# A DLRM tower with part of its tables looked up by matmul: ten features looked up instead of eleven, the work of a chunk in ten mixed slots

## The chip, the cores and the metric

One NeuronCore of a Trainium2 chip. The metric is the device time of the whole program in microseconds.

## The reference

For 2048 samples, 26 ids each pick a row of 128 numbers out of 26 tables (ten of 12,500 rows and more, four of 1250, twelve of 1000); with the sample's dense vector these are 27 vectors. All pairwise products of them go, with the dense features, through three layers.

```python
e = jnp.stack([tbl_0[ids[:, 0]], ..., tbl_25[ids[:, 25]]], axis=1)   # [2048, 26, 128]
sd = jnp.einsum('bfd,bd->bf', e, dense)
ss = jnp.einsum('bfd,bgd->bfg', e, e)
z = jnp.concatenate([dense, sd, ss[:, iu, ju]], axis=1)              # iu, ju: upper triangle
h = jnp.concatenate([z, dense], axis=1)
h = jnp.maximum(h @ W_top1 + b_top1, 0.0)                            # 607 -> 512
h = jnp.maximum(h @ W_top2 + b_top2, 0.0)                            # 512 -> 256
y = h @ W_top3                                                       # 256 -> 1
```

All of it is in 32-bit floats.

## The kernel before, in words

The samples are taken in 8 chunks of 256, each in two halves `q` of 128. There are two ways to get a feature's vectors.

- *Gathered* (15 features, `GATHERED`): GpSimd issues one indirect DMA per feature and half (`gather`, line 224), which puts a row per sample into `rows[q]`; SyncE loads the dense vectors beside them. TensorE transposes these 16 vectors in `NT` = 4 groups of four (`transposes`, line 572) and ScalarE copies each group from PSUM into `vec` (`copy_transposes`, line 406). The gather of group `t` of the next chunk waits until this group's transposes are done.
- *Looked up* (`SMALL` = 11 features with tables of 1000 rows): the tables lie in SBUF, each as 125 partitions of 8 rows, split into a high part and a rest (`table_hi`, `table_lo`). VectorE compares the ids, broadcast to all partitions (`wanted`), with the row numbers and so makes one-hots (`onehots`, line 500). TensorE multiplies table parts by them (`look_up`, line 549). Features go in pairs (`NPAIRS` = 6, the last a single one); a pair has `CS` = 4 groups of one-hots, of which `onehot` holds two, so the third is made when TensorE has used the first. A pair has 32 matmuls of 256 columns, the single feature 16.

For each sample a small matmul then multiplies its 27 vectors by each other (`products_of`, line 586: a burst of 64 for half of a half); ScalarE copies the results into `gram` (`batch`), SyncE stores them to memory and loads them back with a pair per partition (`store_products`, line 294; `load_pairs`, line 304); `mlp` (line 605) runs the upper layers, with `h` = 0 and 1 for the halves of layer 1, 2 for layer 2 and 3 for layer 3.

The order is written out by hand on each engine and is the same on all. A start (lines 672 to 676) loads and splits the tables and looks up chunk 0. Then step `m` (line 645) has, for each half, four slots `h`: a look-up pair for chunk m+1 (in slots 0 to 3 of the first half, 0 and 2 of the second, by `PAIR_OF`), a group of transposes of the half that follows, in the second half a part of `mlp` for chunk m-1, and after every second slot a burst of products of chunk m. Steps 0, 1, 6 are written out; steps 2 to 5 are two rounds of a hardware loop over two chunks (`over_chunks`, line 212). The last step (line 657) has no look-ups: products of half 0, transposes of half 1, products of half 1, the layers of chunk 6, then layer 1 of chunk 7 in halves into the banks of the products (`layer1`, line 205), and layers 2 and 3 for all 256 samples.

Look-ups and transposes fill four PSUM banks `psT` in turn, counted by one pair of semaphores (`t_full`, `t_copied`). Ids of the looked-up features lie in a ring of `WANTED_SLOTS` = 3 pairs; SyncE loads a slot anew when the one-hots of its pair are made (`replace_wanted`, line 272), and in the start the tables behind such a load wait for it too (lines 379 to 384).

Of the kernel before, what the change touches and what calls it, by code (L numbers as in the profile page):

```python
# [6 lines left out]
SMALL = 11  # L7
# [27 lines left out]
def dlrm_tower(nc: bass.Bass, dense, ids, small_ids, tables, w_pairs, w_top1, b_top1, w_top2, b_top2, w_top3, out):  # L35
# [5 lines left out]

    fp32, fp32r, i32 = mybir.dt.float32, mybir.dt.float32r, mybir.dt.int32
# [21 lines left out]
    BATCHES = SUBGROUPS // BATCH  # L64
    KP = 125
# [3 lines left out]
    CS = KS // KC  # L69
    TILES = pair_tiles()  # L70
# [13 lines left out]
    PAIR_PLACE, T_PLACE, STEP_FILLS = {}, [], 0  # L84
    for q in range(Q):
        T_PLACE.append([])
        for h in range(SLOTS):
            if h in PAIR_OF[q]:
                PAIR_PLACE[PAIR_OF[q][h]] = STEP_FILLS
                STEP_FILLS += 1  # L90
            T_PLACE[q].append(STEP_FILLS)
            STEP_FILLS += 1
    BANKS = 4
    assert 2 * STEP_FILLS % BANKS == 0

    START_T = [2 * t for t in range(NT)]
    START_PAIR = [2 * pair + 1 if pair < NT else NT + pair for pair in range(NPAIRS)]
    START_FILLS = NT + NPAIRS
    MLP_FILLS = 4
    WANTED_SLOTS = 3  # L100

    def t_fill(m, q, t):


        if isinstance(m, int) and m == 0 and q == 0:
            return START_T[t]
        if isinstance(m, int) and m == NCHUNK - 1 and q == 1:
            return START_FILLS + STEP_FILLS * m + t
        return START_FILLS + STEP_FILLS * (m + q - 1) + T_PLACE[1 - q][t]

    def small_fill(m, pair):

        if isinstance(m, int) and m == 0:
            return START_PAIR[pair]
        return START_FILLS + STEP_FILLS * (m - 1) + PAIR_PLACE[pair]
# [13 lines left out]
    with ctx:  # L129
# [22 lines left out]
        onehot = sb("onehot", [KP, 2, KC, 2, CHUNK], fp32r)  # L152
# [40 lines left out]
        t_copied = sem("t_copied")  # L193
        gram_full = sem("gram_full")
# [60 lines left out]
        def _(sp):  # L255
# [48 lines left out]
            def load_pairs(m, q):  # L304
# [5 lines left out]
                if isinstance(m, int) and m == 0:  # L310
                    sp.wait_ge(ones_ready, 1)
                elif q is not None:
                    sp.wait_ge(last_ones_ready, 1)

                    sp.wait_ge(pairs_ready, 16 * LOADS * run)
                else:

                    sp.wait_ge(mlp_full, MLP_FILLS * (m - 1) + 2)
# [15 lines left out]

            def step(m, u):
# [11 lines left out]
                replace_wanted(m + 1, 0)  # L347
                if not first:
                    load_pairs(m - 1, None)
                for pair in (1, 2):  # L350
                    replace_wanted(m + 1, pair)
                if not near_end:
                    replace_wanted(m + 1, 3)
                refill(m, u, 1)
                if not near_end:
                    for pair in (4, 5):
                        replace_wanted(m + 1, pair)
# [18 lines left out]
            load_dense(0, 1)  # L376
            for q in range(Q):
                load_index(1, 1, q)
# [15 lines left out]
        def _(act):  # L394
# [3 lines left out]
            def copy_pair(m, u, pair):  # L398

                act.wait_ge(t_full, small_fill(m, pair) + 1)  # L400
                n = min(2, SMALL - 2 * pair)
                copy(places(u, None, G + 1 + 2 * pair, n),
                     psT[small_fill(standing(m, u), pair) % BANKS][:, 0:n * CHUNK].rearrange("d (v b) -> d v b", v=n))\
                    .then_inc(t_copied, 1)
# [12 lines left out]
            def mlp(m, h):  # L417
# [3 lines left out]
                act.wait_ge(mlp_full, MLP_FILLS * m + h + 1)  # L421
                if h < 2:
# [3 lines left out]
                    act.activation(hid1[:, 2 * h:2 * h + 2, :], layer1(m, h)[:, :, :], ACT.Relu).then_inc(mlp_copied, 1)  # L426
                if h == 2:
                    act.activation(hid2[:, 0, :], psM[0][:, 0, :], ACT.Relu, bias=b2[:, 0:1])  # L428
                    act.activation(hid2[:, 1, :], psM[0][:, 1, :], ACT.Relu, bias=b2[:, 1:2]).then_inc(mlp_copied, 1)  # L429
                if h == 3:  # L430

                    size = P if isinstance(m, int) and m == NCHUNK - 1 else CHUNK
                    for c in range(0, CHUNK, size):
                        copied = act.activation(y[:, c:c + size].rearrange("o (n s) -> o s n", s=S),
                                                psM[1][0:1, 0, c:c + size].rearrange("o (s n) -> o s n", s=S), ACT.Copy)
                    copied.then_inc(mlp_copied, 1)
                    act.wait_ge(mlp_copied, MLP_FILLS * (m + 1))
                    act.dma_start(out[bass.ds(m * CHUNK, CHUNK), :].rearrange("b o -> o b"), y).then_inc(y_stored, 16)
# [22 lines left out]
            def last_step(m, u):  # L461
                for g in range(BATCHES):
                    batch(m, u, 0, g)
                for t in range(NT):
                    copy_transposes(m, u, 1, t)
                for g in range(BATCHES):
                    batch(m, u, 1, g)
                for n in (m - 1, m):
                    for h in range(MLP_FILLS):
                        mlp(n, h)  # L470
# [8 lines left out]
            for pair in range(NPAIRS):  # L479
                for i in range(2 * pair + 2, min(2 * pair + 4, SMALL)):  # L480
                    upper(i)
                if pair < NT:
                    copy_transposes(0, 0, 0, pair)
# [5 lines left out]
            act.wait_ge(y_stored, 16 * NCHUNK)  # L489

        @block.vector
        def _(dve):
# [7 lines left out]
            def onehots(m, pair, parts):  # L500
# [3 lines left out]
                used = (CS - 1) * (NPAIRS * m + pair)  # L504
                for c in parts:
# [3 lines left out]
                    if c >= 2:  # L509
                        dve.wait_ge(onehot_used, used + c - 1)  # L510
                    elif not (isinstance(m, int) and m == 0 and pair == 0):
                        if c == 0:
                            dve.wait_ge(onehot_used, used)
                        elif pair == 0:
                            dve.wait_ge(t_full, small_fill(m - 1, NPAIRS - 1) + 1)
                        else:
                            dve.wait_ge(t_full, small_fill(m, pair - 1) + 1)
                    for k in range(KC):
                        o = c * KC + k
                        last = dve.tensor_scalar(onehot[:, c % 2, k, 0:n, :], wanted[0:KP, slot, 0:n, :],  # L520
# [7 lines left out]
            for pair in range(NPAIRS):  # L528
                onehots(0, pair, range(0, 2))
                for i in range(2 * pair, min(2 * pair + 2, SMALL)):  # L530
                    split(i)
                onehots(0, pair, range(2, CS))
# [15 lines left out]
        def _(pe):  # L548
            def look_up(m, u, pair):
# [4 lines left out]
                if not (isinstance(m, int) and m == 0 and fill < BANKS):  # L554
# [168 lines left out]
```

## Time and profile before

| | us |
|---|---|
| three runs | 445.94, 441.48, 445.80 |
| median | 445.80 |
| profiled execution | 442.21 |
| its span, first to last instruction | 440.4 |

The profile's rows are of the profiled execution. PE is TensorE, PEld its weight loads, DVE VectorE, ACT ScalarE, POOL GpSimd, SP SyncE; SPq is SyncE's queue of DMA issues. Times are counted from the start of the span. A matmul of 32-bit floats is two records, a look-up matmul (fp32r) one. "issue" is idle time in which the engine waited for nothing that the profile shows.

### The profile page before, as it was taken

What the parts mean: (1) busy time and instruction counts of PE and PEld (TensorE: products, weight loads), DVE (VectorE), ACT (ScalarE), POOL (GpSimd) and SP (SyncE); (2) the same over time, 40 slices, a digit from 0 to 9 for tenths busy, and PEclk for the clock granted to TensorE, in tenths of its full rate; (3) what the DMA queues carried; (4) which work ended last, traced back from release to release, by engine and by line L of the source; (5) the groups of instructions that cost most, each with busy time, mean ns of one, the idle gap of its engine ahead of it and who ended that gap; (6) DMA issues with size and microseconds to landing.
All of it is one profiled execution on the core that took longest, in us unless ns stands there. A gap on an engine that the chain in (4) does not pass through costs nothing.

```text
span 440.4 us, 14371 instructions
## 1 busy us (share of the span) xinstructions
PE 372.4 (85%) x6208; PEld 332.8 (76%) x6208; DVE 180.9 (41%) x399; ACT 185.4 (42%) x213; POOL 247.0 (56%) x248
## 2 busy tenths in 40 slices
PE   0656678999999988998899689999889999975897
PEld 0556667989888788878787689878778798865775
DVE  2576675656542455125622156226542266100000
ACT  2365114355453534444443245343443344445212
POOL 6788877557777766665655356665656567000000
PEclk9989689899999999999999799999999999996699
DMA  7999339335653465325523443324642364003320
GB/s 146 238 226 230 101 83 220 66 91 135 146 116 65 106 144 103 70 67 126 139 75 68 99 118 81 74 67 113 133 88 61 82 144 100 3 8 95 56 47 0
DMA packets 56774, 45.50 MB, mean 103 GB/s; under 512 B 33900, under 2 KB 50891, under 8 KB 56714
## 3 DMA queue, kind: packets, MB, share of 16 engines
q1 hardware_dynamic: 49018, 28.84, 30.9%
q0 software_dynamic: 7680, 15.74, 14.5%
q8 instruction: 51, 0.84, 0.8%
q14 instruction: 9, 0.07, 0.1%
q10 hardware_dynamic: 16, 0.01, 0.0%
HBM read 38.80 MB, written 5.76 MB: 101 GB/s over the span
## 4 chain that ended last, share of the span: by engine, by line
PE 76%; issue 9%; DVE 8%; ACT 3%; DMA 2%; POOL 1%; DVEq 0%
PE psT L566 38%; PE psG L601 11%; PE psM L629 8%; DVE onehot L520 7%; PE psM L636 6%; PE psT L583 5%; PE psM L625 3%; DMA rows<-in_tbl,index 2%; DVE table_lo L497 2%; PE psM L641 2%; ACT vec L396 1%; PE psG L629 1%; ACT hid L429 1%; POOL rows L236 1%; ACT hid L428 0%
## 5 line engine op out<-in xcount | busy, mean ns | idle before, releaser
L236 POOL DMA_INDIRECT rows<-in_tbl,index x240 | 246.0, 1025 | 125.9 <-issue 68.1
L520 DVE TENSOR_SCALAR onehot<-wanted,row_of 125x512 fp32r<-125x512 int32 (+1 forms) x384 | 166.4, 482 | 201.3 <-PE psT L566 189.8
L566 PE MATMUL psT<-onehot,table_hi 125*128 125x256 f32 x704 | 191.6, 307 | 24.2 <-DVE table_lo L497 11.2
L396 ACT ACTIVATE vec<-psT 128x512 f32<-128x512 f32 x112 | 124.0, 1192 | 138.8 <-PE psT L566 138.7
L566 PE MATMUL psT<-onehot,table_lo 125*128 125x256 f32 x704 | 180.9, 291 | 1.6 <-issue 1.6
L566 PEld LDWEIGHTS psT<-onehot,table_hi 125*128 125x128 f32 x704 | 140.8, 200 | 38.6 <-issue 16.7
L566 PEld LDWEIGHTS psT<-onehot,table_lo 125*128 125x128 f32 x704 | 141.3, 201 | 0.0
L601 PE MATMUL psG<-vec 128*27 128x26 f32 x4096 | 53.8, 194 | 20.1 <-issue 15.5
L601 PEld LDWEIGHTS psG<-vec 128*27 128x27 f32 x4096 | 45.5, 106 | 31.2 <-issue 26.2
L583 PE MATMUL psT<-ident,rows 128*128 128x128 f32 x256 | 39.7, 283 | 15.2 <-DMA rows<-in_tbl,index 15.2
L396 ACT ACTIVATE gram<-psG 123x416 f32<-123x416 f32 x32 | 29.5, 921 | 34.6 <-PE psG L601 34.5
L583 PEld LDWEIGHTS psT<-ident,rows 128*128 128x128 f32 x256 | 31.6, 146 | 16.4 <-issue 15.2
L629 PE MATMUL psM<-pairs,w1p 118*128 118x256 f32 (+1 forms) x168 | 41.9, 386 | 0.0
L629 PEld LDWEIGHTS psM<-pairs,w1p 118*128 118x128 f32 (+1 forms) x168 | 32.7, 194 | 4.9
L636 PE MATMUL psM<-hid,w 128*128 128x256 f32 x128 | 29.1, 381 | 0.0
L636 PEld LDWEIGHTS psM<-hid,w 128*128 128x128 f32 x128 | 23.6, 190 | 3.3 <-ACT hid L426 0.4
L426 ACT ACTIVATE hid<-psM 128x512 f32<-128x512 f32 x14 | 8.4, 598 | 31.1 <-PE psM L629 31.1
L396 ACT ACTIVATE table_hi<-vec 125x1024 fp32r<-125x1024 f32 x11 | 11.7, 1063 | 20.9 <-DMA vec<-in_tbl 20.9
L625 PE MATMUL psM<-dense_t,w1d 128*128 128x256 f32 x56 | 17.4, 392 | 0.0
L497 DVE TENSOR_TENSOR table_lo<-vec,table_hi 125x1024 fp32r<-125x1024 f32 x11 | 13.0, 1214 | 2.7 <-ACT table_hi L396 2.7
L641 PE MATMUL psM<-hid,w 128*1 128x256 f32 x32 | 8.2, 378 | 4.8 <-ACT hid L429 4.8
L428 ACT ACTIVATE hid<-psM,b 128x256 f32<-128x256 f32 x8 | 3.8, 474 | 19.0 <-PE psM L636 19.0
(22 smaller groups left out, 49.9 us busy)
## 6 DMA issues: line engine op xcount, KB each, us to landing
wanted<-in_small_ids SPq DMA_DIRECT2D x40, 256.0 KB, 5.4
vec<-in_tbl SPq DMA_DIRECT2D x11, 448.0 KB
products<-gram SPq DMA_DIRECT2D x28, 175.5 KB
rows<-in_tbl,index POOLq DMA_INDIRECT x240, 3.1
pairs<-products SPq DMA_DIRECT2D x21, 104.0 KB
rows<-in_r_dense_features SPq DMA_DIRECT2D x16, 64.0 KB
wanted<-in_small_ids SPq DMA_DIRECT2D x8, 128.0 KB
w1p<-in_W_pairs SPq DMA_DIRECT2D x1, 702.0 KB
```

Of the source, the lines that this page charges most:

```text
L236: pool.indirect_dma_start(out=rows[q][:, v * D:(v + 1) * D], out_offset=None, in_=tables[GATHERED[v]], in_offset=bass.IndirectOffsetOnAxis ...
L396: return act.activation(o, i, ACT.Copy)
L426: act.activation(hid1[:, 2 * h:2 * h + 2, :], layer1(m, h)[:, :, :], ACT.Relu).then_inc(mlp_copied, 1)
L497: dve.tensor_tensor(table_lo[:, i, :], staged[i % STAGES][0:KP, :], table_hi[:, i, :].bitcast(fp32), ALU.subtract).then_inc(lo_ready, 1)
L520: last = dve.tensor_scalar(onehot[:, c % 2, k, 0:n, :], wanted[0:KP, slot, 0:n, :], row_of[0:KP, o:o + 1], None, ALU.is_equal)
L566: last = pe.matmul(psT[bank][:, f * CHUNK:(f + 1) * CHUNK], part[:, 2 * pair + f, o * D:(o + 1) * D], onehot[:, c % 2, k, f, :], start=f = ...
L583: last = pe.transpose(psT[bank][:, v % 4 * P:(v % 4 + 1) * P], rows[q][:, v * D:(v + 1) * D], ident[:, :])
L601: last = pe.matmul(psG[g][STRIP * s:STRIP * s + V, n * W:(n + 1) * W], vec[u][:, at:at + V], vec[u][:, at:at + W], start=True, stop=True)
L625: pe.matmul(to, w1d[:, j * P:(j + 1) * P], dense_t[u][:, :, groups], start=True, stop=False)
L629: last = pe.matmul(to, w1p[0:end, t, j * P:(j + 1) * P], mine[0:end, t, samples], start=False, stop=t == KT - 1)
L636: last = pe.matmul(psM[0][:, j, :], w2[:, t, j * P:(j + 1) * P], hid1[:, t, :], start=t == 0, stop=t == J1 - 1)
L641: last = pe.matmul(psM[1][0:1, 0, :], w3[:, t:t + 1], hid2[:, t, :], start=t == 0, stop=t == J2 - 1)
```

## The change

One feature moves from the looked-up to the gathered ones: 10 looked up (five whole pairs), 16 gathered, and with the dense vector 17 vectors to transpose, in five groups of which the last is the dense vector alone. A half has five slots. Each of the ten slots of a step has half a look-up (two groups of one-hots), one group of transposes, in the second half a part of `mlp`, and, but for the fifth slot, a piece of products of 32 samples. Look-ups get two PSUM banks and semaphores of their own (`psL`, `small_full`, `small_copied`), transposes keep two. The ring of ids holds five pairs, so a slot is loaded a whole chunk ahead, and in the start the tables no longer wait for such a load. In the last step the layers of chunk 6 stand between the transposes of half 1, and all layers of chunk 7 are run for each half on its own, in the ordinary banks. The diff, cut to its core:

```diff
-SMALL = 11
+SMALL = 10
...
+    PIECES = 2 * BATCHES
+    PIECE = SUBGROUPS // PIECES
...
+    RING = 2
...
-    SLOTS = 4
+    SLOTS = 5
...
-    PAIR_OF = [{0: 0, 1: 1, 2: 2, 3: 3}, {0: 4, 2: 5}]
...
-    BANKS = 4
+    assert 2 * NPAIRS == Q * SLOTS
+    BANKS = 2
...
-    WANTED_SLOTS = 3
+    WANTED_SLOTS = 5
...
         psT = [pb(f"psT{i}", [P, 512]) for i in range(BANKS)]
+        psL = [pb(f"psL{i}", [P, 512]) for i in range(BANKS)]
...
-        def layer1(m, h):
-            return psG[h][:, :].rearrange("p (k n) -> p k n", k=2) if isinstance(m, int) and m == NCHUNK - 1 else psM[h]
+        def mlp_fill(m, q):
+            return MLP_FILLS * (m if q is None else m + q)
...
-            for pair in (1, 2):
+            for pair in range(1, WANTED_SLOTS):
                 load_wanted(0, pair)
-                for i in (2 * pair, 2 * pair + 1):
+                for i in range(2 * pair, min(2 * pair + 2, SMALL + 1)):
                     load_table(i)
...
-            for pair in range(WANTED_SLOTS):
-                replace_wanted(0, pair)
-                for i in (2 * pair + 6, 2 * pair + 7):
-                    load_table(i)
-            for pair in range(WANTED_SLOTS, NPAIRS):
+            if WANTED_SLOTS == NPAIRS:
+                if SMALL % 2 == 0:
+                    load_table(SMALL)
...
+            for pair in range(NPAIRS - WANTED_SLOTS, NPAIRS):
                 replace_wanted(0, pair)
```

In ScalarE's order of a step:

```diff
                     for h in range(SLOTS):
-                        if h in PAIR_OF[q]:
-                            copy_pair(m + 1, 1 - u, PAIR_OF[q][h])
+                        if (q * SLOTS + h) % 2 == 1:
+                            copy_pair(m + 1, 1 - u, (q * SLOTS + h) // 2)
                         copy_transposes(*following(m, u, q), h)
-                        if q == 1 and not first:
+                        if q == 1 and not first and h < MLP_FILLS:
                             mlp(m - 1, h)
-                        if h % 2 == 1:
+                        if h in (1, 3):
                             batch(m, u, q, h // 2)
```

In TensorE's:

```diff
             def step(m, u):
                 first = isinstance(m, int) and m == 0
                 for q in range(Q):
                     for h in range(SLOTS):
-                        if h in PAIR_OF[q]:
-                            look_up(m + 1, 1 - u, PAIR_OF[q][h])
+                        unit = q * SLOTS + h
+                        look_up(m + 1, 1 - u, unit // 2, range(CS // 2) if unit % 2 == 0 else range(CS // 2, CS))
                         transposes(*following(m, u, q), h)
-                        if q == 1 and not first:
-                            mlp(m - 1, 1 - u, h)
-                        if h % 2 == 1:
-                            products_of(m, u, q, h // 2)
+                        if h < PIECES:
+                            if q == 1 and not first:
+                                mlp(m - 1, 1 - u, h)
+                            products_of(m, u, q, h)

             def last_step(m, u):
-                for g in range(BATCHES):
-                    products_of(m, u, 0, g)
+                for piece in range(PIECES):
+                    products_of(m, u, 0, piece)
                 for t in range(NT):
                     transposes(m, u, 1, t)
-                for g in range(BATCHES):
-                    products_of(m, u, 1, g)
-                for h in range(MLP_FILLS):
-                    mlp(m - 1, 1 - u, h)
-                for q in range(Q):
-                    for h in range(2):
-                        mlp(m, u, h, q)
-                for h in range(2, MLP_FILLS):
-                    mlp(m, u, h)
+                    if t < MLP_FILLS:
+                        mlp(m - 1, 1 - u, t)
+                for h in range(MLP_FILLS):
+                    if h == 0:
+                        for piece in range(PIECES):
+                            products_of(m, u, 1, piece)
+                    mlp(m, u, h, 0)
+                for h in range(MLP_FILLS):
+                    mlp(m, u, h, 1)
```

The first piece of a half waits for the copies of the half's transposes, and in half 0 also for that of the chunk's last look-up (`small_copied`).

## Rows read from the trace of the kernel before

**Rows 1.** The page's chain that ended last, shares of the span by engine.
```profile
PE 76%; issue 9%; DVE 8%; ACT 3%; DMA 2%; POOL 1%; DVEq 0%
```
**Rows 2.** Windows by stage: stretch and length, engines' busy us (x instructions), granted clock, DMA.
```profile
62.95:100.68 37.73, 34.90 (x720) 31.85 (x720) 21.64 (x50) 17.57 (x20) 23.88 (x24) 0.95 0.53 121
100.68:147.28 46.60, 44.96 (x781) 39.72 (x773) 21.20 (x48) 22.32 (x26) 35.92 (x36) 1.00 0.50 114
147.28:347.94 200.66, 180.96 (x3090) 161.18 (x3089) 82.03 (x192) 86.63 (x100) 121.61 (x124) 0.98 0.43 96
248.33:253.70 5.37, 5.36 (x25) 5.37 (x26) 1.76 (x4) 0.00 (x0) 0.00 (x0) 0.50 0.66 148
...
393.10:440.40 47.30, 35.00 (x694) 29.68 (x681) 0.00 (x0) 14.17 (x21) 0.00 (x0) 0.86 0.23 48
```
**Rows 3.** Timeline of TensorE's weight loads in step 2: start us, us, engine, line.
```profile
166.24 0.19 PEld L566 LDWEIGHTS psT<-onehot,table_hi 125*128 125x128 f32 x1 [0.25 <-DVE onehot L520]
...
168.12 0.46 PEld L583 LDWEIGHTS psT<-ident,rows 128*128 128x128 f32 x4
...
170.49 0.19 PEld L566 LDWEIGHTS psT<-onehot,table_hi 125*128 125x128 f32 x1
```
**Rows 4.** Waits of the weight loads, 147.28 to 347.94: us in total, times, longest.
```profile
PEld psG L601 <- issue: 14.2, 35, 1.6
PEld psT L566 <- DVE onehot L520: 7.8, 22, 0.6
```
**Rows 5.** Timeline of the weight loads of one burst of products in step 5.
```profile
308.22 0.81 PEld L601 LDWEIGHTS psG<-vec 128*27 128x27 f32 x73 [0.17 <-issue]
310.61 0.55 PEld L601 LDWEIGHTS psG<-vec 128*27 128x27 f32 x55 [1.57 <-issue]
```
**Rows 6.** DMA from 308 to 310 us: queue, packets, MB, share of 16 engines.
```profile
q8 instruction: 1, 0.02, 2.7%
```
**Rows 7.** The same queue in the whole span, from the page.
```profile
q8 instruction: 51, 0.84, 0.8%
```
**Rows 8.** Timeline of the weight loads behind the jump of the loop.
```profile
248.33 0.28 PEld L566 LDWEIGHTS psT<-onehot,table_hi 125*128 125x128 f32 x1 [3.56 <-issue]
```
**Rows 9.** Timeline of the weight loads, upper layers of chunk 4 in step 5.
```profile
328.33 0.30 PEld L625 LDWEIGHTS psM<-dense_t,w1d 128*128 128x128 f32 x2
...
331.69 0.58 PEld L583 LDWEIGHTS psT<-ident,rows 128*128 128x128 f32 x4
...
340.38 3.32 PEld L636 LDWEIGHTS psM<-hid,w 128*128 128x128 f32 x16
...
345.04 0.52 PEld L641 LDWEIGHTS psM<-hid,w 128*1 128x1 f32 x4 [0.73 <-ACT hid L429]
```
**Rows 10.** Waits of GpSimd, 147.28 to 347.94: us in total, times, longest.
```profile
POOL rows L236 <- issue: 35.5, 105, 3.8
```
**Rows 11.** Timeline of ScalarE at the end of the start: copies of the last two pairs.
```profile
56.91 1.18 ACT L396 ACTIVATE vec<-psT 128x512 f32<-128x512 f32 x1 [7.90 <-PE psT L566]
62.65 0.69 ACT L396 ACTIVATE vec<-psT 128x256 f32<-128x256 f32 x1 [4.56 <-PE psT L566]
```
**Rows 12.** Timeline of SyncE's DMA issues in the last step.
```profile
394.37 3.92 SPq L302 DMA_DIRECT2D products<-gram  x4
401.59 3.74 SPq L324 DMA_DIRECT2D pairs<-products  x6
...
416.50 3.50 SPq L302 DMA_DIRECT2D products<-gram  x4
422.47 3.73 SPq L324 DMA_DIRECT2D rows<-products  x6
```
**Rows 13.** Timeline of the weight loads in the last step.
```profile
396.57 1.50 PEld L601 LDWEIGHTS psG<-vec 128*27 128x27 f32 x128 [2.37 <-issue]
...
425.33 0.30 PEld L625 LDWEIGHTS psG<-dense_t,w1d 128*128 128x128 f32 x2 [0.44 <-issue]
...
428.90 0.30 PEld L625 LDWEIGHTS psG<-dense_t,w1d 128*128 128x128 f32 x2
```

More of the change, by code:

```diff
@@ L333, in refill, with has_next @@
                     load_index(m + 2, u, q)
+            def has_next(pair, more):
+                return more or pair + WANTED_SLOTS < NPAIRS
             def step(m, u):
@@ L346, in step @@
                 refill(m, u, 0)
-                replace_wanted(m + 1, 0)
+                more = not near_end
+                if has_next(0, more):
+                    replace_wanted(m + 1, 0)
                 if not first:
@@ L350, in step @@
                 for pair in (1, 2):
-                    replace_wanted(m + 1, pair)
-                if not near_end:
-                    replace_wanted(m + 1, 3)
+                    if has_next(pair, more):
+                        replace_wanted(m + 1, pair)
                 refill(m, u, 1)
-                if not near_end:
-                    for pair in (4, 5):
+                for pair in (3, 4):
+                    if has_next(pair, more):
                         replace_wanted(m + 1, pair)
@@ L481, in _ @@
                     upper(i)
-                if pair < NT:
-                    copy_transposes(0, 0, 0, pair)
+                copy_transposes(0, 0, 0, pair)
                 copy_pair(0, 0, pair)
@@ L503, in onehots @@
                 slot, n = pair % WANTED_SLOTS, min(2, SMALL - 2 * pair)
-                used = (CS - 1) * (NPAIRS * m + pair)
+                fill = small_fill(m, pair)
                 for c in parts:
@@ L548, in _, with look_up @@
         def _(pe):
-            def look_up(m, u, pair):
+            def look_up(m, u, pair, parts):
                 fill = small_fill(m, pair)
@@ L553, in look_up @@
                 n = min(2, SMALL - 2 * pair)
-                if not (isinstance(m, int) and m == 0 and fill < BANKS):
-                    pe.wait_ge(t_copied, fill - BANKS + 1)
-                if isinstance(m, int) and m == 0:
-                    pe.wait_ge(lo_ready, 2 * pair + n)
-                for c in range(CS):
+                if parts[0] == 0:
+                    if not (isinstance(m, int) and m == 0 and fill < BANKS):
+                        pe.wait_ge(small_copied, fill - BANKS + 1)
+                    if isinstance(m, int) and m == 0:
+                        pe.wait_ge(lo_ready, 2 * pair + n)
+                for c in parts:
                     pe.wait_ge(onehot_ready, CS * (NPAIRS * m + pair) + c + 1)
@@ L584, in transposes, with products_of @@
                 last.then_inc(t_full, 1)
[L586 to L589 removed]
+            def products_of(m, u, q, piece):
+                g = piece * PIECE // BATCH
+                if piece == 0:
                     pe.wait_ge(t_copied, t_fill(m, q, NT - 1) + 1)
[L592 to L598 removed]
+                    if q == 0:
+                        pe.wait_ge(small_copied, small_fill(m, NPAIRS - 1) + 1)
+                if piece * PIECE % BATCH == 0:
+                    if isinstance(m, int) and m == 0 and q == 0:
+                        if g == 0:
+                            pe.wait_ge(products_clear, 1)
+                    else:
+                        pe.wait_ge(gram_copied, BATCHES * (Q * m + q) + g - 1)
+                for i in range(piece * PIECE, (piece + 1) * PIECE):
+                    n = i % BATCH
                     for s in range(S):
[L600 removed]
+                        at = (q * P + i * S + s) * V
                         last = pe.matmul(psG[g][STRIP * s:STRIP * s + V, n * W:(n + 1) * W],
                                          vec[u][:, at:at + V], vec[u][:, at:at + W], start=True, stop=True)
[L603 removed]
+                if (piece + 1) * PIECE % BATCH == 0:
+                    last.then_inc(gram_full, 1)
             def mlp(m, u, h, q=None):
```

140 lines of the change are left out of this document (59 added, 81 removed).

## The prediction

> **What bounds the kernel now.** I read the chain of waits first: three quarters of the span is TensorE, 9% "issue" (TensorE idle with nothing to wait for that the profile shows), 8% VectorE making one-hots [rows 1]. The windows by stage give the shape of the run [rows 2]: a start of 62.95 us, step 0 of 37.73 (no upper layers in it), six steps up to 393.10, and a last step of 47.30. In steps 1 to 5 TensorE has work in 90 to 96% of the time, VectorE and ScalarE in under half, GpSimd in 61 to 77%. So a step is as long as TensorE's list of work plus the gaps in it; the timeline of the weight loads shows both:
>
> - half a look-up (16 matmuls) takes 168.12 - 166.24 = 1.88 us, 0.1175 each; ahead of it stands 0.25 for VectorE, because the third group of one-hots can only be made when the first has been used [rows 3]. From 147 to 348 us these waits are 7.8 us, 22 times [rows 4]; the matmuls still running ahead make each some 0.1 longer;
> - four transposes take 0.43; the 64 sample products (each two records) last from 168.58 to 170.49, 1.91 us [rows 3], with a gap of 0.17 ahead [rows 5];
> - some bursts of products break off. At 309.03, after 73 of 128 weight loads, TensorE idles 1.57 us for "issue" [rows 5]. In that stretch the instruction queue delivers one packet [rows 6]; all its packets are 51 with 0.84 MB [rows 7], while about 2 x 6208 records were executed: some 240 instructions a packet, and a burst is 256 in 1.4 us. I take it that a burst empties what is there faster than the next packet comes. In the 200 us of steps 2 to 5 "issue" ahead of products is 14.2 us in 35 waits [rows 4]: 29 small gaps of 0.19, and six breaks of 8.7 us;
> - the jump back of the hardware loop costs 3.56 us at 248.33 [rows 8], and TensorE then runs at a granted clock of 0.50, 1.2 of 2.4 GHz, for 5.37 us [rows 2], 2.6 us lost;
> - the upper layers take 3.36 (328.33 to 331.69) for half of layer 1, twice, and 3.32 for layer 2; about 0.85 for layer 3, behind 0.73 for ScalarE [rows 9]. Together 10.9.
>
> Step 1 has no break: 10.9 + 5 pairs x 4.2 + the single feature 2.6 + 8 x 0.43 + 4 x 1.91 + 0.73 = 46.3, against 46.60 measured [rows 2]. The list is complete.
>
> **The change, by step.** (1) 160 look-up matmuls for 176: -1.9. (2) A slot holds half a look-up, a group of transposes and 32 samples of products. Between two halves now lie 0.43 and 1.04 us in which VectorE makes the next group (two instructions of 21.20 / 48 = 0.44 or a little more [rows 2]), so its wait goes in eight of ten slots. In the fifth slot of each half, without products, some 0.25 stays. Waits of 2.6 become 0.5: -2.1. (3) Two single transposes of the dense features more: +0.25. (4) Eight bursts for four, each with its 0.17: +0.7. (5) Layer 3 comes a whole slot after layer 2, so its wait goes: -0.7. Sum -3.8: a step without breaks goes from 46.6 to 42.8. Bounds 41.6 (no gap left) and 44.5 (half of the old waits left).
>
> (6) The breaks: a piece is 128 instructions, and look-up and transposes ahead of the next add 40 in 2.3 us, so 256 instructions need some 3.3 us. A burst that lasts 1.4 and breaks for 1.1 to 1.6 puts a packet 2.5 to 3.0 us off. So they go. The jump back stays, 3.56 + 2.6.
> Step 0, 37.73, loses its break (1.9, and 1.5 at half clock) and 2.7 by (1) to (4), so 31.7; steps 1 to 5 take 42.8; step 6, 45.16 before, 41.4; the jump 6.1. Sum 293.2 for 330.15: **-37**.
>
> (7) GpSimd: 32 gathers a chunk for 30. From 147 to 348 us one takes 121.61 / 124 = 0.98 [rows 2] and the pause after it 35.5 / 105 = 0.34 [rows 10]: 32 x 1.32 = 42.2, just under 42.8, and a gather is released a whole step before its rows are used. Hidden; the cover is thin, since the 43 us in which GpSimd now waits for transposes go.
>
> (8) Waits that are added: look-ups and transposes have two banks each, so a group of transposes waits for the copy of the one before last, two slots (6.7 us) earlier; behind it on TensorE stands the whole list. ScalarE's copy takes 1.18 [rows 11], so this is hidden, as is the products' wait for the last look-up's copy, half a slot behind it. The ring of five ids takes waits off SyncE's queue, which no one waits for: 0, bounds 0 and -0.5 a step.
>
> (9) Start: a pair's tables, one-hots and look-ups follow one another. The single feature costs the time between the copies at 56.91 and 62.65 [rows 11]: **-5.7**; bounds -3 (its matmuls alone) and -8 (tables also earlier, as their loads no longer wait behind ids).
>
> (10) The end. Before, chunk 6's upper layers stand behind the last products and cover the trip of chunk 7's products to memory and back. Now they stand between the last transposes. Count from the end of step 6. From SyncE's stores to its loads are 401.59 - 394.37 = 7.22, the loads 3.74, a landing some 2.47 (420.00 to 422.47) [rows 12]: 13.4, so chunk 6's pairs are there at about 12.4. TensorE waits 2.0 for the copies of the last fills, does the products of half 0 in 5.3 (two bursts of 1.5 and a break of 2.37 [rows 13]) and a group of transposes, and stands at 7.7 before the upper layers. It idles 4.7, and the clock falls (2.6 lost). With 10.9 of layers and 2.8 of transposes and waits: 28.7. Copies of y and dense features, an estimate, 1.9; products 5.3; copy 1.2: 37.1. The trip of the last half is 422.47 - 416.50 + 3.73 + 2.47 = 12.2 [rows 12]: 49.3. The upper layers of half 0 (7 us) cover only part of it; TensorE idles 5 us and the clock falls again. Then layer 1 at 428.90 - 425.33 = 3.57 [rows 13], the 7.93 that now follow it to the end, shortened to 5.6 by half of layer 2 and smaller copies, and 2.6 for the clock: 61.1. The stage was 47.30: **+13.8**. Bounds 53 (no fall of the clock, no break) and 66 (a break more in each half).
>
> **Sum.** The profiled run took 442.2 (span 440.4 and 1.8 around it): 442.2 - 37.0 - 5.7 + 13.8 = **413.3 us**. The median of the three runs, 445.8, is 3.6 above it, the lowest 441.5; a median after may stand as much above my figure.
>
> **A rule weighed.** In the trace a burst of 256 instructions runs dry while one packet of some 240 comes [rows 5 to 7]. The Trainium skill (Runtime: NRT & Kernel Launch, Instruction fetch mechanics) says that blocks of 256 instructions are fetched while the block before executes, with which this agrees, but also that TensorE holds 2048 of them. By that a burst of 256 could not run dry, the break would be something else, and the sum would be rival A's.
>
> **Rivals.**
> A. The breaks don't come from bursts and stay. For it: many bursts run through whole, as the one that ends at 170.49 [rows 3]. Against: a packet comes in the break. Price 1.9 + 1.5 in step 0 and 8.7 in steps 2 to 5: 425. Chance 0.10.
> B. GpSimd becomes the bound, from 1.34 us a gather. For it: 1.32 now, and more transfers in a shorter step. At 1.45 a step is 46.4, 3.6 x 6 = 22: 435. Against: it starts almost a step ahead. 0.07.
> C. The end costs little, as pairs are there in time and the clock doesn't fall: 53, so 405; with steps of 42 it is 400. 0.13.
> D. Slower than before: products in every slot outrun the instruction queue in every step. Half 0 executes 706 instructions in 15.8 us instead of 800 in some 20. If a packet takes longer than 3.3 us, each of six a step waits for the excess. At 4.5 it is 1.2 x 6 x 7 = 50, 463; it is slower than before from a packet of 4.1. For it: the jump back waits 3.56. 0.04.
> E. A, B and a tail of 66 add up to within 1% of before. 0.03.
> My forecast: 0.63.
>
> **How the numbers follow.** A measurement of this kernel tells about 1% from no change. Slower: D, 0.04. Within: E, 0.03. Faster: the rest, 0.93. The bounds of the likeliest case (steps -7 to +10, start +/-2.7, tail -8 to +5, not all at once) give 402 to 425; for 8 in 10 I reach to C's lower end and most of the way to B: 400 to 430.
>
> **What would show it.** Steps of 42 to 43.5 us and a start under 58. "Issue" ahead of products under 0.3 but for the jump back and the last step. TensorE's waits for one-hots only in the fifth slots. GpSimd still waiting for transposes in each step. In the last step an idle TensorE ahead of chunk 6's layer 1 and of the last half's, each followed by a granted clock of 0.5, and about 60 us after step 6. Wrong if breaks of over a microsecond stand in the pieces, if transposes wait for gathered rows, or if the last step is under 53.

## The result and the profile after

The changed kernel takes 415.04 us (median of 4 runs, 412.93 to 416.80) against 443.77 for the kernel before on the same chip: a ratio of 0.9351, with an interval of 0.9273 to 0.943. The forecast was 413.3, within 400 to 430. Executions that run over 1.5% above the fastest of their kernel are left out of the ratios and their intervals, here and below. The profiled execution took 414.39 us, with a span of 412.6.

The profile's chain of waits, shares of the span by engine:

```profile
PE 75%; DMA 9%; issue 5%; SPq 4%; ACT 3%; DVE 2%; POOL 1%; ACTq 0%; DVEq 0%
```

Against [rows 1], "issue" fell from 9 to 5% and VectorE from 8 to 2%. DMA rose from 2 to 9%, and SyncE's queue, not there before, has 4%; by its lines most of both are stores and loads of products. The windows are cut at the starts of the steps (stretch and length, busy us of PE, PEld, DVE, ACT and POOL, granted clock, DMA share, GB/s): step 0, step 1, steps 2 to 6, the last stage, and three short stretches, behind the loop's jump and in the last stage.

```profile
58.60:91.58 32.98, 31.25 (x706) 28.69 (x707) 18.48 (x41) 18.65 (x20) 25.66 (x25) 1.00 0.57 134
91.58:133.98 42.40, 42.23 (x758) 37.67 (x758) 18.63 (x40) 21.76 (x27) 32.34 (x34) 1.00 0.44 114
133.98:352.80 218.82, 211.82 (x3791) 189.42 (x3790) 92.92 (x198) 109.66 (x130) 159.32 (x159) 0.99 0.44 103
...
352.80:412.60 59.80, 36.58 (x688) 31.21 (x685) 0.27 (x1) 16.20 (x28) 0.00 (x0) 0.86 0.18 37
...
224.11:227.20 3.09, 3.08 (x16) 3.09 (x17) 0.94 (x2) 0.00 (x0) 2.30 (x3) 0.59 0.73 181
367.02:372.10 5.08, 5.05 (x14) 4.10 (x15) 0.00 (x0) 0.00 (x0) 0.00 (x0) 0.57 0.27 40
401.50:406.10 4.60, 4.57 (x24) 4.60 (x25) 0.00 (x0) 0.38 (x1) 0.00 (x0) 0.56 0.00 0
```

Beside [rows 2], the start is 4.35 us shorter (58.60 for 62.95), step 0 4.75, steps 1 to 6 31.2 (261.22 for 292.42), and the last stage 12.50 longer. That adds up to the 27.8 by which the span fell. In step 1 TensorE has work in 42.23 of 42.40 us, so there is little left in a step without a break but its list of work.

The timeline of the weight loads (start us, us, engine, line and operation, and in brackets the idle time before and what ended it): two pieces of products in step 3, the second of them broken, the loop's jump, and the gaps of the last stage:

```profile
179.10 0.63 PEld L607 LDWEIGHTS psG<-vec 128*27 128x27 f32 x64 [0.17 <-issue]
...
189.10 0.81 PEld L607 LDWEIGHTS psG<-vec 128*27 128x27 f32 x60 [0.17 <-issue]
191.13 0.14 PEld L607 LDWEIGHTS psG<-vec 128*27 128x27 f32 x4 [1.23 <-issue]
...
224.11 0.19 PEld L567 LDWEIGHTS psL<-onehot,table_hi 125*128 125x128 f32 x1 [4.60 <-issue]
...
354.60 2.24 PEld L607 LDWEIGHTS psG<-vec 128*27 128x27 f32 x199 [1.81 <-ACT vec L397]
...
359.17 0.57 PEld L607 LDWEIGHTS psG<-vec 128*27 128x27 f32 x57 [2.33 <-issue]
...
367.02 0.29 PEld L630 LDWEIGHTS psM<-dense_t,w1d 128*128 128x128 f32 x1 [6.82 <-issue]
...
384.24 2.24 PEld L607 LDWEIGHTS psG<-vec 128*27 128x27 f32 x255 [1.52 <-ACT vec L397]
...
388.60 0.10 PEld L607 LDWEIGHTS psG<-vec 128*27 128x27 f32 x1 [2.12 <-issue]
...
401.50 0.29 PEld L630 LDWEIGHTS psM<-dense_t,w1d 128*128 128x128 f32 x1 [5.82 <-issue]
```

A piece now costs a gap of 0.17 or 0.33 and seldom breaks: between 58.6 and 350 us three breaks of more than 0.6 us are left beside the jump's, 1.63 (at 66.68), 1.23 (above) and 1.07 (at 282.20), where [rows 5] showed one of nine. In the last stage TensorE stands still for 6.82 and 5.82 us, and the windows show that it then runs at 0.57 and 0.56 of full speed.

The waits in total: of the weight loads, then of GpSimd, both from 100 to 350 us (us, times, longest):

```profile
PEld psG L607 <- issue: 12.5, 44, 1.2
PEld psL L567 <- issue: 5.1, 3, 4.6
PEld psL L567 <- DVE onehot L520: 1.9, 9, 0.3
...
PEld psM L630 <- DMA pairs<-products: 0.3, 1, 0.3
...
POOL rows L224 <- issue: 54.5, 179, 0.3
POOL rows L224 <- PE psT L584: 1.8, 6, 0.3
```

One-hots cost 1.9 us in 9 waits where 200 us of before held 7.8 in 22 [rows 4]. No copy of ScalarE holds TensorE, and no gathered row does. GpSimd hardly waits for transposes any more.

SyncE's issues of the last stage, which answer to [rows 12]:

```profile
352.27 4.02 SPq L290 DMA_DIRECT2D products<-gram  x4
359.45 3.74 SPq L312 DMA_DIRECT2D pairs<-products  x6
363.23 4.38 SPq L290 DMA_DIRECT2D products<-gram  x4
370.34 3.74 SPq L312 DMA_DIRECT2D rows<-products  x6
389.75 3.50 SPq L290 DMA_DIRECT2D products<-gram  x4
395.75 3.74 SPq L312 DMA_DIRECT2D rows<-products  x6
```

Chunk 6's products leave at 352.27 and are needed as pairs at once; the last half's leave at 389.75. TensorE's long gaps end 3.8 and 2.0 us after the last of the loads has been issued (363.19 and 399.49).

### The profile page after: what moved, and what is told of

It is laid out like the page before. It is cut to its first block, busy times and chain, and to the rows that moved or that the text cites. A ratio compares the mean times of both kernels' runs of the same rounds, so it can differ in the third digit from the quotient of the medians.

```text
span 412.6 us, 14092 instructions
## 1 busy us (share of the span) xinstructions
PE 353.4 (86%) x6116; PEld 317.1 (77%) x6116; DVE 163.2 (40%) x334; ACT 187.1 (45%) x224; POOL 262.0 (64%) x264
## 4 chain that ended last, share of the span: by engine, by line
PE 75%; DMA 9%; issue 5%; SPq 4%; ACT 3%; DVE 2%; POOL 1%; ACTq 0%; DVEq 0%
PE psL L567 38%; PE psM L634 10%; PE psG L607 10%; PE psM L641 6%; PE psT L584 6%; PE psM L630 4%; DMA products<-gram 3%; DMA pairs<-products 3%; SPq L312 2%; SPq L290 2%; DMA rows<-in_tbl,index 2%; ACT vec L397 2%; PE psM L646 1%; DVE table_lo L499 1%; DVE onehot L520 1%
## 5 line engine op out<-in xcount | busy, mean ns | idle before, releaser
L224 POOL DMA_INDIRECT rows<-in_tbl,index x256 | 261.0, 1020 | 78.8 <-issue 74.7
L520 DVE TENSOR_SCALAR onehot<-wanted,row_of 125x512 fp32r<-125x512 int32 x320 | 149.8, 512 | 183.3 <-PE psL L567 175.0
L567 PE MATMUL psL<-onehot,table_hi 125*128 125x256 f32 x640 | 171.5, 304 | 18.4 <-issue 11.6
L567 PE MATMUL psL<-onehot,table_lo 125*128 125x256 f32 x640 | 163.0, 290 | 0.0
L567 PEld LDWEIGHTS psL<-onehot,table_hi 125*128 125x128 f32 x640 | 127.4, 199 | 25.0 <-issue 16.9
L567 PEld LDWEIGHTS psL<-onehot,table_lo 125*128 125x128 f32 x640 | 127.6, 199 | 0.2 <-issue 0.2
L397 ACT ACTIVATE vec<-psT 128x512 f32<-128x512 f32 (+1 forms) x80 | 85.4, 1068 | 54.5 <-PE psT L584 53.5
L397 ACT ACTIVATE vec<-psL 128x512 f32<-128x512 f32 x40 | 48.4, 1210 | 63.2 <-PE psL L567 63.2
L630 PE MATMUL psM<-dense_t,w1d 128*128 128x256 f32 (+1 forms) x72 | 21.9, 389 | 12.3 <-DMA pairs<-products 6.6
L641 PE MATMUL psM<-hid,w 128*128 128x256 f32 (+1 forms) x144 | 29.8, 357 | 0.1
L499 DVE TENSOR_TENSOR table_lo<-vec,table_hi 125x1024 fp32r<-125x1024 f32 x10 | 11.9, 1224 | 2.6 <-ACT table_hi L397 2.6
```

The source lines that it names most:

```text
L224: pool.indirect_dma_start(out=rows[q][:, v * D:(v + 1) * D], out_offset=None, in_=tables[GATHERED[v]], in_offset=bass.IndirectOffsetOnAxis ...
L397: return act.activation(o, i, ACT.Copy)
L499: dve.tensor_tensor(table_lo[:, i, :], staged[i % STAGES][0:KP, :], table_hi[:, i, :].bitcast(fp32), ALU.subtract).then_inc(lo_ready, 1)
L520: last = dve.tensor_scalar(onehot[:, c % RING, k, 0:n, :], wanted[0:KP, slot, 0:n, :], row_of[0:KP, o:o + 1], None, ALU.is_equal)
L567: last = pe.matmul(psL[bank][:, f * CHUNK:(f + 1) * CHUNK], part[:, 2 * pair + f, o * D:(o + 1) * D], onehot[:, c % RING, k, f, :], start= ...
L630: pe.matmul(to, w1d[:, j * P:(j + 1) * P], dense_t[u][:, :, groups], start=True, stop=False)
```

## The experiments

The theory was the prediction's: bursts of 256 instructions run dry, two halves of a look-up close together wait for one-hots, GpSimd is hidden, and the new order of the end costs what the last stage shows. Its rivals were A (the breaks don't come from bursts) and B (GpSimd is at its limit). The experiments are told in groups; medians are compared through the ratio to the kernel before, run beside each on the same chip, and sizes are read from profiled spans. Repeated executions of one kernel spread over 1 to 2%, so a difference of some 4 us between single spans is weak.

**Bursts of 64 in the changed kernel.** Two pieces follow one another in slots 1 and 3 of a half:

```diff
-                            products_of(m, u, q, h)
+                            if h % 2 == 1:
+                                products_of(m, u, q, h - 1)
+                                products_of(m, u, q, h)
```

> The changed kernel with its products in bursts of 64 samples again, after the transposes of slots 1 and 3, in place of pieces of 32 in four slots; all else as changed. Theory (a burst of 256 instructions outruns the instruction queue): four gaps a step fewer give back 0.7 us a step, some 5 us in all, but breaks of 1.1 to 1.6 us come back ahead of products or look-ups in the first halves of steps, 8 to 12 us in all: 418 to 423 us for 415.0, and the 'issue' waits ahead of products show several over a microsecond. Rival A (the breaks have nothing to do with the length of a burst): only the gaps go, 410 us.

Measured: 427.09 us, ratio 0.9564 (0.9475 to 0.9652), span 425.5, 12.9 above the changed kernel's. Breaks over 0.8 us in the steps, without the loop's jump, rise from 3.9 to 11.7 us; the two longest of them are in the timeline of its weight loads, and its windows show the clock behind them:

```profile
68.33 0.29 PEld L567 LDWEIGHTS psL<-onehot,table_hi 125*128 125x128 f32 x1 [4.35 <-issue]
...
251.66 0.29 PEld L567 LDWEIGHTS psL<-onehot,table_lo 125*128 125x128 f32 x1 [3.59 <-issue]
```

```profile
68.33:72.50 4.17, 4.13 (x19) 4.17 (x20) 1.22 (x3) 0.00 (x0) 3.26 (x4) 0.50 0.40 112
251.66:256.20 4.54, 4.54 (x21) 4.54 (x22) 2.23 (x5) 0.60 (x2) 3.56 (x4) 0.50 0.19 50
```

The breaks stand a little behind a burst and are longer than those of before, and two of them lead to half clock. Of the 12.9 us, 4.9 stand in step 0 (37.88 for 32.98), where kernels with pieces showed breaks of up to 4.42 us too (see the last section); 10.3 stand in steps 1 to 6, and start and last stage give 2.3 back. So what the bursts cost for sure is nearer 10 us. Where a step has no break, it is even shorter: step 1 takes 41.48 for 42.40, with four bursts and their gaps in place of eight pieces.

**Pieces of 32 in the kernel before.** The same thing the other way round, and nothing else of the change: `products_of` takes a piece, half a batch, and is called in each of the four slots, with the waits for the banks at the first half of a batch. The call in a step:

```diff
-                        if h % 2 == 1:
-                            products_of(m, u, q, h // 2)
+                        products_of(m, u, q, h)
```

> The kernel before with one part of the change: a piece of 32 samples of products in each of its eight slots, in place of a burst of 64 in every second; still eleven features looked up in whole pairs, one ring of four banks. Theory: the breaks of steps 0 and 2 to 5 go (8.7 us, and 3.4 in step 0 with its slow clock), four more gaps a step cost some 0.7 each step: 435 to 438 us for 442 to 444, ratio 0.98 to 0.99; the jump of the loop and the last step keep theirs. Rival A: breaks stay, gaps are added, 447 us, ratio 1.01.

Measured: 433.95 us, ratio 0.9758 (0.9688 to 0.9828), span 430.5, 9.9 below that of before. In the steps three breaks are left, 1.26, 1.35 and 0.92, where the kernel before had nine between 0.65 and 1.86, 11.9 us in sum. With both runs, rival A falls.

The DMA records of the traces show the link break by break. The kernel before, the changed one and these two runs have 20 breaks over 0.6 us in their steps, the jump's left out, that the weight loads' timeline puts down to "issue". Each of them ends 1.2 to 1.6 us after an instruction packet of 16 KB has ended, though such packets come some 7 us apart. In the changed kernel, the break from 189.91 to 191.13 us has its packet from 188.66 to 189.72.

**Whole look-ups.** A whole look-up in every second slot, so that its two halves follow one another as before:

```diff
-                        look_up(m + 1, 1 - u, unit // 2, range(CS // 2) if unit % 2 == 0 else range(CS // 2, CS))
+                        if unit % 2 == 0:
+                            look_up(m + 1, 1 - u, unit // 2, range(CS))
```

> The changed kernel with a whole look-up of four groups of one-hots in every second slot in place of half a look-up in each. Theory: VectorE's wait of 0.25 to 0.45 us ahead of the third group comes back in all five pairs of a step, less the waits of the two fifth slots: +1.5 to 2 us a step, 425 to 429 us for 415.0, and the weight loads' waits for one-hots rise from 1.9 us (9 times) to 9 us or more between 100 and 350 us. Rival (the waits are hidden whatever the slots hold, and the gain came from the feature alone): 415 us.

Measured: 438.32 us, ratio 0.9825 (0.9745 to 0.9905), span 436.3: 23.7 above the changed kernel, about twice what was expected. The waits of the weight loads from 60 to 360 us hold the part that was meant; for the changed kernel the same row says 2.2 us, 10 times:

```profile
PEld psL L567 <- DVE onehot L520: 8.8, 32, 0.5
```

But the breaks came back too, 8.5 us for 3.9: in the first half's slots without a look-up, only a group of transposes stands between two pieces. The edit changed two things. To part them, the same was done to the kernel with bursts of 64, where no pieces are left to crowd.

> The kernel of e1_bursts_of_64 with whole look-ups in every second slot. The run e3 put whole look-ups beside pieces of products that then stood only a group of transposes apart, so it mixed two costs; here the bursts are as in e1 in both. Theory: what is left between this and e1 is VectorE's wait in the middle of a look-up, 0.35 to 0.45 us in five pairs less 0.5 in the fifth slots: +1.2 to 1.8 us a step, 8 to 12 us over e1 (0.956 of the kernel before), so 0.975 to 0.985. Rival (e3's loss came from breaks alone): as e1.

Measured: 442.33 us, ratio 1.0075 (1.0021 to 1.0128), span 437.6, 12.1 above the kernel with bursts of 64 alone. By the ratios it is 5.1%, some 22 us; but the two ran on different chips, and beside this one the kernel before spread from 436.79 to 449.44 us, so the spans are read here. Waits from 60 to 360 us of this kernel, then of the one with bursts of 64:

```profile
PEld psL L567 <- DVE onehot L520: 9.0, 33, 0.5
```

```profile
PEld psL L567 <- DVE onehot L520: 1.3, 8, 0.2
```

In steps 1, 5 and 6, where neither has a break over a microsecond, it is 3.4, 2.1 and about 2.4 us a step longer. The starts of the weight loads split this up: the look-ups take 2.6, 1.9 and 1.7 us more, with a break of 0.68 in the first of them, and the products 0.6 to 1.0. So whole look-ups cost some 1.7 to 2 us a step, near the 2.1 of the prediction; the wait rows show 1.1 of it, and where the rest goes was not shown. Over seven steps this is 12 to 14 us, an estimate from these steps, above the 8 to 12 expected. The span's 12.1 is not this sum: the seven steps differ by 7.9 us, since the kernel with bursts alone has its break of 3.59 and the half clock behind it in step 4, and the rest is in the start and the last stage, which are the same in both programs. With both orders undone, the change has no gain left, 1.0075, with the 12.5 us that the end costs in it. It also shows that the two belong together: where look-ups are whole, pieces bring little (spans of 436.3 and 437.6, breaks of 8.5 and 8.2 us). That there is then too little work between pieces is the likely reason.

**The end as before.** In the last step all transposes of half 1 come first, then its products, then chunk 6's layers, then chunk 7 half by half as in the change; TensorE and ScalarE follow the same order. TensorE's part:

```diff
                     transposes(m, u, 1, t)
-                    if t < MLP_FILLS:
-                        mlp(m - 1, 1 - u, t)
+                for piece in range(PIECES):
+                    products_of(m, u, 1, piece)
                 for h in range(MLP_FILLS):
-                    if h == 0:
-                        for piece in range(PIECES):
-                            products_of(m, u, 1, piece)
+                    mlp(m - 1, 1 - u, h)
+                for h in range(MLP_FILLS):
                     mlp(m, u, h, 0)
```

> The changed kernel with the order of its last step put back: all transposes of half 1, its products, then the upper layers of chunk 6, then those of chunk 7 half by half as in the change. Theory (the layers of chunk 6 covered the trip of the last products to memory and back): the stretch behind step 6 falls from 59.8 us to 46 to 49, no idle TensorE of 5 us or more in it, 401 to 405 us for 415.0. Rival (the end is long because chunk 7's layers 2 and 3 run twice for 128 samples): it stays near 57, 412 us.

Measured: 402.66 us, ratio 0.9016 (0.8931 to 0.91). Its last stage in the windows:

```profile
353.11:401.40 48.29, 35.07 (x688) 29.33 (x686) 0.27 (x1) 15.79 (x28) 0.00 (x0) 0.93 0.23 46
```

48.29 us for 59.80, at a mean clock of 0.93 for 0.86, and no gap of the weight loads over 1.83 us: 11.5 of the 12.5 us by which the change lengthened this stage are the order alone. SyncE now issues the last half's stores at 374.48 instead of 389.75, and chunk 6's layers cover their trip.

**The changed kernel beside GpSimd with more to do.** GpSimd clears a spare tile of 128 x 256 after every fourth or every second gather. For this its program is written out without the loop.

```diff
+                            if v % 2 == 1:
+                                done = (G // 2) * (Q * m + q) + v // 2
...
+                                pool.memset(spare[:, :], 0.0).then_inc(spare_done, 1)
```

> The changed kernel itself, beside the other three of this call on one chip: the anchor. 0.935 of the kernel before, as measured.

> The changed kernel with GpSimd slowed: after every fourth gather it clears a spare tile of 128 x 256 (about 0.35 us with its pause, 64 of them, some 23 us in all; its program is written out without the loop). Theory (TensorE is the bound; in the changed kernel a group's gathers are issued 13 to 39 us ahead of its transposes, the lead being 13 us at chunk 2 and growing by some 4 us a chunk): the lead shrinks to 5 us or more and nothing waits: within 0.5% of the anchor. Rival B (GpSimd, which never rests now, is the bound): + 20 us or so, 5% over the anchor.

> The same with a clear after every second gather, 128 of them, some 46 us in all. Theory: 46 us more over eight chunks is 5.8 a chunk, against a lead of 13 to 39: transposes begin to wait for gathered rows from chunk 3 on, and the end is 8 to 15 us later than the anchor, 2 to 4%. Rival B: + 40 us or more, 10%.

Measured: 416.06 us (0.9421, interval 0.9289 to 0.9552) for the changed kernel, 421.79 (0.9555, 0.9426 to 0.9684) after every fourth, 425.36 (0.9643, 0.9543 to 0.9742) after every second. GpSimd's groups (line, operation, count, busy us and mean ns, idle before) after every fourth:

```profile
L226 POOL DMA_INDIRECT rows<-in_tbl,index x256 | 257.5, 1006 | 69.9 <-issue 68.7 <-DMA index<-in_ids 1.1 <-PE psT L592 0.2
L234 POOL MEMSET spare<- 128x256 f32 x64 | 25.7, 401 | 0.0
```

and after every second, with the matmuls' waits from 95 to 360 us:

```profile
L226 POOL DMA_INDIRECT rows<-in_tbl,index x256 | 258.2, 1008 | 60.8 <-issue 59.4 <-DMA index<-in_ids 1.1 <-PE psT L592 0.3
L234 POOL MEMSET spare<- 128x256 f32 x128 | 52.3, 409 | 0.0
```

```profile
PE psT L592 <- DMA rows<-in_tbl,index: 5.9, 4, 2.5
```

A gather with its pause and its share of the clearing takes (257.5 + 68.7 + 25.7) / 256 = 1.37 us in the one and 1.44 in the other; in the changed kernel it is (261.0 + 74.7) / 256 = 1.31. At 1.37, which is some 44 us a chunk and hardly more than the 43.5 of a mean step of the changed kernel, no transpose waits for a row, and the span is 414.8 for 412.8, with a break of step 0 that is 2.7 us longer. At 1.44 transposes wait, and the span is 9.4 longer. Whether the median after every fourth, 5.7 us above that of the changed kernel beside it, holds a cost that the profile doesn't show stays open; the intervals overlap.

**Without the loop.** The kernel with the end as before, with all seven steps written out on every engine:

```diff
-            for u in range(2):
-                step(u, u)
-            with eng.Fori(1, NCHUNK // 2 - 1) as c:
-                for u in range(2):
-                    step(2 * c + u, u)
-            step(NCHUNK - 2, 0)
+            for m in range(NCHUNK - 1):
+                step(m, m % 2)
```

> The kernel of the run e4_end_as_before with all seven steps written out on every engine, without the hardware loop. Theory: the jump back (4.6 us of 'issue' and some 1.5 at half clock) goes: 6 us less than e4, 0.889 of the kernel before, and no 'issue' wait of 3 us or more in steps 1 to 6. Rival (a packet has to come at that place anyway, since the instructions of a jump and of straight code come by the same queue, or the larger program breaks elsewhere): as e4, 0.902.

Measured: 398.72 us, ratio 0.8954 (0.8796 to 0.9111). It was run again beside the kernel with the end as before:

> The kernel of e6_no_loop again, beside the other two on one chip: about 0.89 of the kernel before; 1 to 1.5% under e4 beside it, if what the jump costs is gained, and equal to it if the instructions come as late anyway.

> The kernel of e4_end_as_before again, as the anchor: 0.90 of the kernel before.

398.91 us (0.9055, 0.8976 to 0.9133) and 405.93 (0.9206, 0.9083 to 0.933). Steps 3 and 4 take 41.88 and 42.18 where the loop's kernel beside it takes 46.83 and 43.75: the jump, with the half clock behind it, costs 6.5 us. Step 0 showed a break of 4.42 and, in the second run, of 4.09, where the kernels with the loop and this end had 1.21 and 2.90, so part of the gain was given back in these executions. This version is the fastest that was run, some 4% below the changed kernel.

**Weights loaded later.** The break of step 0 stands where the 1.2 MB of the upper layers' weights come in. Here their loads are moved to the end of step 0 on SyncE's queue, ahead of the stores of chunk 0's products; the rest is the kernel without the loop.

```diff
-                if first:
-                    sp.dma_start(w1p[0:KR, :, :], w_pairs.rearrange("(t r) n -> r t n", r=KR)).then_inc(w_loaded, 16)
...
                         replace_wanted(m + 1, pair)
+                if first:
+                    sp.dma_start(w1p[0:KR, :, :], w_pairs.rearrange("(t r) n -> r t n", r=KR)).then_inc(w_loaded, 16)
```

> The kernel of e6_no_loop (order of the last step put back, no hardware loop) with the loads of the upper layers' weights (1.2 MB) moved from the head of step 0 on SyncE's queue to its end. Theory (the break in step 0, 4.4 us in e6, 1.6 in the changed kernel, is an instruction packet held up by these loads): no break of over 1 us in step 0, 3 to 6 us less than e6 beside it, 0.88 of the kernel before. Rival (it is the place in the code, where a block of instructions ends, that decides): the break stays within 1 us, the time as e6.

Measured: 404.13 us, ratio 0.9204 (0.9114 to 0.9293). No gain, and by the medians 5 us above the version beside it. The step was cured, though: step 0 has no gap over 0.4 us and takes 30.91 us for 36.34. Step 1 takes 50.95 for 43.37. The timelines show what the moved loads met there (of weight loads, then the same place among the matmuls):

```profile
101.16 0.31 PEld L603 LDWEIGHTS psG<-vec 128*27 128x27 f32 x31 [1.90 <-issue]
...
114.54 0.30 PEld L626 LDWEIGHTS psM<-dense_t,w1d 128*128 128x128 f32 x2 [3.55 <-issue]
114.58 0.67 PE L626 MATMUL psM<-dense_t,w1d 128*128 128x256 f32 x2 [3.34 <-DMA pairs<-products]
```

A piece of products breaks: its instruction packet runs from 98.56 to 99.72 us, as the weights' last packets and the first of chunk 0's stores follow one another, and which of the two counts is open. Chunk 0's products, whose four stores behind these loads take SyncE 9.36 us to issue, come back as pairs 3.3 us late; the granted clock is 0.66 in the 5 us behind that. What the move saved in one step it lost in the next. The expectation of a net gain was wrong; its reason, that the break of step 0 goes with these loads, was borne out against the kernel without the loop: its packet starts 8.5 and 7.6 us into the step in the two runs of that kernel, and 3.3 here.

## Why the prediction was right, and where it wasn't

- **Steps, terms (1) to (5).** Forecast 42.8 a step; step 1 took 42.40 and step 2 42.49, both without a break. The one-hot term measured some 1.7 to 2 us for 2.1. The gaps of the pieces are 0.9 for 0.7, by step 1 of the kernel with bursts of 64 alone. The waits over 0.1 us that are left for one-hots come at the look-ups behind the fifth slots, as predicted.
- **The breaks, (6).** "So they go" was too much: three of 1.07 to 1.63 us are left, two of them in the pieces, which the prediction itself had named as a sign of being wrong. Their cause is the one named: pieces took 9.9 us from the kernel before, bursts gave some 10 back to the changed one, and each break ends behind an instruction packet. The sum had 12.1 for them. Its six breaks of 8.7 us are 8.2 in the trace, and two ahead of look-ups, 1.15 at 174.60 and 0.65 at 277.48, were not counted. Step 0 took 32.98 for 31.7 because its break stayed; in the kernel without the loop, moving the weights' loads away removed it. The 31.7 takes 2.7 us off for terms (1) to (4), which add up to 3.05, so it should have been 31.3.
- **The rule weighed.** By the Trainium skill (Runtime: NRT & Kernel Launch, Instruction fetch mechanics) TensorE holds 2048 instructions, and a burst of 256 could not run dry. The runs decide against it here: cutting bursts of 256 into 128 gave a ratio of 0.9758, and each break ends behind an instruction packet.
- **The jump.** 6.1 forecast, 6.5 measured by writing the loop out. By the same section of the Trainium skill a taken branch out of the loaded pages forces a fetch of its target before execution goes on; the 4.60 us at 224.11, absent without the loop, agree: an instruction packet starts 1.9 us into that gap and ends 1.7 us before TensorE goes on.
- **GpSimd, (7).** It is hidden, as forecast, but two statements missed. "GpSimd still waiting for transposes in each step" did not hold: it waits 1.8 us in 250, so it runs freely and on. And "the cover is thin" was mis-sized: rival B was to begin at 1.34 us a gather and to cost 22 us at 1.45, while at 1.37 nothing waits and 1.44 costs 9.4. The prediction named the head start as an argument, but its price compared a chunk's gathers with a step and left out that the rows lie ready: in the changed kernel, from the last gather of a group to its transposes pass 12.8 us at the least behind the start, in chunk 1, and 24 to 41 in the last chunk. That lead has to be used up before a step grows, down to the 4 to 5 us that the rows needed to come in where transposes waited longest after every second gather. After every fourth, 11.3 us of it were left, so only the other run puts the lead to the test.
- **The added waits, (8).** No weight load waits for a copy between 100 and 350 us. Right.
- **The start, (9).** -4.4 for -5.7. The sign and the bounds held, the "start under 58" did not (58.60); starts of kernels with the same start code ranged from 55.53 to 59.74 us, so the rest was not pursued.
- **The end, (10).** +12.5 for +13.8, with both gaps where they were put: 6.82 for 4.7 and 5.82 for 5 us, and half clock behind both. The first is longer since chunk 6's pairs came at 14.2 us of the stage instead of 12.4, most of it as TensorE went on 3.8 us after the last load's issue and not 2.47. Rival C had the opposite, and fell. That it was the order, and not the halves or the banks, is shown by the end as before.

The sum came out 1.1 us below the profiled execution. Errors offset each other in it: the start and step 0 were 2.6 us too short, steps 1 to 6 0.3 too long (261.5 for 261.22), and the end 1.3 too long.

## What to carry to other kernels

When an engine is busy over 95% in its steps, count its list of work and then its gaps, by cause; a new order of the same work can remove two kinds of gaps at once, and each may need the other to be removed. Whatever is reordered in the steady part, look at the last stage by itself: work that covered a trip through memory there has to stay behind the stores that begin the trip. A resource that seems to fill its step exactly is not yet the bound if it has built up a lead; the length of the lead says how much it bears.

## What the hardware showed that was not expected

- The break of step 0 varies from 0.50 us (pieces in the kernel before) to 4.42 between executions that load 1.2 MB of weights beside it, and is gone where the loads are moved, with a break of 1.90 in the step that they were moved to. In the break of 4.42 the instruction packet itself took 1.3 us, and TensorE went on 1.4 us behind it; the packet started late, 1.8 us after TensorE had run dry. What delays its start by more or less was not settled.
- The break behind the loop's jump differs from kernel to kernel, 3.56 us before, 4.60 after, 4.3 to 5.2 in the other versions with the loop, and the granted clock was 0.59 in the 3.1 us behind it in the changed kernel.
- With more work on GpSimd its pauses between gathers shrank, 74.7 us in 245 to 59.4 us with 128 clearings, so 52.3 us of added work cost GpSimd itself about 34 (258.2 + 59.4 + 52.3 for 261.0 + 74.7).
